# First attention of a fused network: P and V in two parts, P·V for two query tiles at once, the projection two tiles later

### What does this kernel compute?

```python
q = jnp.einsum('bhwc,cd->bhwd', y, wq).reshape(b, h * w, -1)
k = jax.nn.relu(jnp.einsum('bhwc,cd->bhwd', y, wk)).reshape(b, h * w, -1)
v = jnp.einsum('bhwc,cd->bhwd', y, wv).reshape(b, h * w, -1)
scores = jnp.einsum('bqd,bkd->bqk', q, k) * attn_scale
attn = jax.nn.softmax(scores, axis=-1)
out = jnp.einsum('bqk,bkd->bqd', attn, v).reshape(b, h, w, -1)
return jnp.einsum('bhwd,dc->bhwc', out, wo)
```

### What does the change do?

V and the turned probabilities are stored as a high F32R part and a low part (the rest). ScalarE makes all high parts, in two halves of 512 columns for each tile, and VectorE all low parts, by subtracting the high part from PSUM. The turned probabilities of two tiles lie side by side (256 columns), and the product with V is done for the pair with three F32R products for each block of keys, half of the blocks in each of two steps. ScalarE copies the result of a pair at once. The projection of tile m and its addition to the residual move from step m+3 to step m+5.

```diff
-        val = sb("b_val", [P, M, P])
+        val = Split(k, "b_val", [P, M, P], ctx)
...
-        probT = [sb(f"b_probT{i}", [P, 8, P]) for i in range(2)]
-        attT = [sb(f"b_attT{i}", [P, P]) for i in range(2)]
+
+        probT = [Split(k, f"b_probT{i}", [P, 8, 2 * P], ctx) for i in range(2)]
+        attT = [sb(f"b_attT{i}", [P, 2 * P]) for i in range(2)]
+        PAIRED = M // 2
...
+        halves = [slice(0, 4), slice(4, 8)]
+        of_tile = lambda m: slice(m % 2 * P, m % 2 * P + P)
...
-                            pe.wait_ge(t_half0, b * M + m)
-                            pe.wait_ge(t_half1, b * M + m)
+                            pe.wait_ge(t_low, (b * M + m) * 2)
...
-                    def out(m):
-                        pe.wait_ge(t_half0, b * M + m + 1)
-                        pe.wait_ge(t_half1, b * M + m + 1)
-                        if m:
-                            pe.wait_ge(o_taken, b * M + m)
-                        for kb in range(8):
-                            mm = t.matmul(OUT, val[:, kb], probT[m % 2][:, kb], start=(kb == 0), stop=(kb == 7))
-                        mm.then_inc(o_ready, 1)
+                    def out(pair, half):
+                        if half == 0:
+                            pe.wait_ge(t_low, (b * M + 2 * pair) * 2 + 4)
+                            if pair:
+                                pe.wait_ge(o_taken, b * PAIRED + pair)
+                        to = probT[pair % 2]
+                        for kb in range(half * 4, half * 4 + 4):
+                            mm = product(t, OUT, (val.hi[:, kb], val.lo[:, kb]), (to.hi[:, kb], to.lo[:, kb]),
+                                         first=(kb == 0), last=(kb == 7))
+                        if half:
+                            mm.then_inc(o_ready, 1)
...
-                        if 2 <= m:
-                            out(m - 2)
                         if 3 <= m:
-                            project(m - 3)
+                            out((m - 3) // 2, (m - 3) % 2)
+                        if 5 <= m:
+                            project(m - 5)
...
-                        project_in(b + 1, range(4))
-                    out(M - 1)
+                        project_in(b + 1, range(2))
+                    project(M - 4)
+                    if not last:
+                        project_in(b + 1, range(2, 4))
+                    project(M - 3)
+                    for half in range(2):
+                        out(PAIRED - 1, half)
+                    if not last:
+                        project_in(b + 1, range(4, 5))
                     project(M - 2)
                     if not last:
-                        project_in(b + 1, range(4, 5))
+                        project_in(b + 1, range(5, 6))
                     project(M - 1)
...
                     def take_turned(m):
-                        dve.wait_ge(t_ready, b * M + m + 1)
-                        if m >= 2:
-                            dve.wait_ge(o_ready, b * M + m - 1)
-                        v.tensor_copy(probT[m % 2][:, 0:4], TR[:, 0:4]).then_inc(t_half0, 1)
+                        if m >= 4:
+                            dve.wait_ge(o_ready, b * PAIRED + m // 2 - 1)
+                        to = probT[m // 2 % 2]
+                        for half, some in enumerate(halves):
+                            dve.wait_ge(t_high, (b * M + m) * 2 + half + 1)
+                            v.tensor_tensor(to.lo[:, some, of_tile(m)], TR[:, some], to.hi[:, some, of_tile(m)].bitcast(F32),
+                                            ALU.subtract).then_inc(t_low, 1)
...
-                        if 3 <= m:
-                            add(m - 3)
+                        if 5 <= m:
+                            add(m - 5)
...
+                    add(M - 4)
+                    add(M - 3)
                     if not last:
                         split_in(b + 1)
                     add(M - 2)
...
                     def take_turned(m):
                         act.wait_ge(t_ready, b * M + m + 1)
-                        if m >= 2:
-                            act.wait_ge(o_ready, b * M + m - 1)
-                        s.copy(probT[m % 2][:, 4:8], TR[:, 4:8]).then_inc(t_half1, 1)
...
+                        if m >= 4:
+                            act.wait_ge(o_ready, b * PAIRED + m // 2 - 1)
+                        for some in halves:
+                            s.copy(probT[m // 2 % 2].hi[:, some, of_tile(m)], TR[:, some]).then_inc(t_high, 1)
...
+                        if m == 0:
+                            take_v()
                         if 1 <= m:
                             take_turned(m - 1)
-                        if 2 <= m:
-                            take_out(m - 2)
+                        if m >= 4 and m % 2 == 0:
+                            take_out(m // 2 - 2)
```

More of the change, by code:

```diff
@@ L395, in attention0 @@
         s_ready, max_ready, prob_ready = sem("b_scores_ready"), sem("b_max_ready"), sem("b_probs_ready")
-        t_ready, t_half0, t_half1 = sem("b_turned_ready"), sem("b_turned_half0"), sem("b_turned_half1")
+        t_ready, t_high, t_low, v_high = sem("b_turned_ready"), sem("b_turned_high"), sem("b_turned_low"), sem("b_v_high")
         o_ready, o_taken, z_ready, z_added = (sem("b_out_ready"), sem("b_out_taken"), sem("b_proj_out_ready"),
@@ L401, in attention0 @@
         TR = ps[:, 4:6].rearrange("p a (b n) -> p (a b) n", n=P)
-        OUT, Z = ps[:, 6, 0:P], ps[:, 7, 0:P]
+        OUT, Z = ps[:, 6, 0:2 * P], ps[:, 7, 0:P]
+        halves = [slice(0, 4), slice(4, 8)]
+        of_tile = lambda m: slice(m % 2 * P, m % 2 * P + P)
         q_hi, q_lo = (part[:].rearrange("d (w h) -> d h w", h=H) for part in (qT.hi, qT.lo))
@@ L478, in turn @@
                         mm.then_inc(t_ready, 1)
-                    def out(m):
-                        pe.wait_ge(t_half0, b * M + m + 1)
-                        pe.wait_ge(t_half1, b * M + m + 1)
-                        if m:
-                            pe.wait_ge(o_taken, b * M + m)
-                        for kb in range(8):
-                            mm = t.matmul(OUT, val[:, kb], probT[m % 2][:, kb], start=(kb == 0), stop=(kb == 7))
-                        mm.then_inc(o_ready, 1)
+                    def out(pair, half):
[9 more added lines that the diff above has]
+                            mm.then_inc(o_ready, 1)
                     def project(m):
-                        pe.wait_ge(o_taken, b * M + m + 1)
+                        pe.wait_ge(o_taken, b * PAIRED + m // 2 + 1)
                         if m:
                             pe.wait_ge(z_added, b * M + m)
-                        t.matmul(Z, attT[m % 2][:], wo[:], start=True, stop=True).then_inc(z_ready, 1)
+                        t.matmul(Z, attT[m // 2 % 2][:, of_tile(m)], wo[:], start=True, stop=True).then_inc(z_ready, 1)
                     for m in range(M + 1):
@@ L501, in batch @@
                             turn(m - 1)
-                        if 2 <= m:
-                            out(m - 2)
                         if 3 <= m:
-                            project(m - 3)
+                            out((m - 3) // 2, (m - 3) % 2)
+                        if 5 <= m:
+                            project(m - 5)
                     if not last:
                         pe.wait_ge(rest_chain, b * 4 + 4)
-                        project_in(b + 1, range(4))
-                    out(M - 1)
+                        project_in(b + 1, range(2))
[7 more added lines that the diff above has]
+                        project_in(b + 1, range(4, 5))
                     project(M - 2)
                     if not last:
-                        project_in(b + 1, range(4, 5))
+                        project_in(b + 1, range(5, 6))
                     project(M - 1)
                     if not last:
-                        project_in(b + 1, range(5, 6))
                         pe.wait_ge(z_added, b * M + M)
@@ L564, in take_v @@
                     def take_v():
-                        for half in range(2):
-                            dve.wait_ge(v_ready, b * 2 + half + 1)
-                            v.tensor_copy(val[:, 4 * half:4 * half + 4], TR[:, 4 * half:4 * half + 4]).then_inc(v_taken, 1)
+                        for half, some in enumerate(halves):
+                            dve.wait_ge(v_high, b * 2 + half + 1)
+                            v.tensor_tensor(val.lo[:, some], TR[:, some], val.hi[:, some].bitcast(F32),
+                                            ALU.subtract).then_inc(v_taken, 1)
                     def largest(m):
@@ L638, in take_turned, with take_v, take_out @@
                         act.wait_ge(t_ready, b * M + m + 1)
-                        if m >= 2:
-                            act.wait_ge(o_ready, b * M + m - 1)
-                        s.copy(probT[m % 2][:, 4:8], TR[:, 4:8]).then_inc(t_half1, 1)
[L643 to L647, removed]
+                        if m >= 4:
```

(20 more changed lines are left out.)

### Where does the old version spend its time?

The page is one execution under the profiler, slowest core; times in us unless marked ns, Lnnn a source line. Parts: engine busy times, 40 slices in busy tenths (PEclk is TensorE's granted clock), DMA queues, the critical chain, the costliest instruction groups (busy, mean ns, idle before and its releaser), DMA issues. The chain is left out here.

```text
span 1131.5 us, 20106 instructions
## 1 busy us (share of the span) xinstructions
PE 887.4 (78%) x6569; PEld 705.0 (62%) x6570; DVE 774.6 (68%) x1839; ACT 592.8 (52%) x1274; POOL 270.9 (24%) x290
## 2 busy tenths in 40 slices
PE   3499999958175369999913688897989668999998
PEld 2377977836164269999912456565666446777775
DVE  3465667686926946666616577786868647889887
ACT  0044443434426445554502655666767557888885
POOL 1395000032300064444157772411000000000000
PEclk8799999969586569999966899898999788999999
DMA  9703000000001045565414854432430014443330
GB/s 383 309 7 113 8 0 0 1 0 1 1 1 74 1 113 152 153 151 148 119 49 126 213 156 116 111 100 77 111 75 2 1 39 125 124 109 83 93 83 19
DMA packets 57467, 100.44 MB, mean 89 GB/s; under 512 B 7730, under 2 KB 29250, under 8 KB 55992
## 3 DMA queue, kind: packets, MB, share of 16 engines
q1 hardware_dynamic: 52856, 90.30, 27.6%
q0 software_dynamic: 4544, 9.32, 3.6%
HBM read 81.76 MB, written 17.83 MB: 88 GB/s over the span
## 5 line engine op out<-in xcount | busy, mean ns | idle before, releaser
L2260 DVE TENSOR_REDUCE f_neg_max<-psum 128x1 f32<-128x128 f32 (+7 forms) x128 | 95.9, 751 | 24.6 <-PE psum L2071 23.7
L2356 ACT ACTIVATE f_prob<-psum,f_neg_max 128x128 f32<-128x128 f32 (+7 forms) x128 | 95.0, 743 | 31.3 <-DVE f_neg_max L2260 29.8
L1788 DVE TENSOR_TENSOR e_weighted_lo<-e_weighted,e_weighted_hi 128x512 fp32r<-128x512 f32 x128 | 88.5, 691 | 23.3 <-ACT e_weighted_hi L1722 17.4
L1716 ACT ACTIVATE e_hid<-psum,f_b 128x512 f32<-128x512 f32 x128 | 87.6, 690 | 31.5 <-PE psum L90 29.6
L1401 POOL DMA_INDIRECT e_x_in<-x_rows,e_gather_from x78 | 74.3, 952 | 109.9 <-PE psum L1423 56.8
L2085 PE MATMUL psum<-ident,f_prob 128*128 128x128 f32 x576 | 90.4, 286 | 12.1 <-DVE f_probT L2266 7.1
L1784 DVE TENSOR_TENSOR e_weighted<-e_hid,e_gate_all 128x512 f32<-128x512 f32 x128 | 87.6, 685 | 10.1 <-DMA e_gate_all<-gate_rows 10.1
L1722 ACT CAST e_weighted_hi<-e_weighted 128x512 fp32r<-128x512 f32 x128 | 78.4, 612 | 7.7 <-DVE e_weighted L1784 7.7
L1479 ACT ACTIVATE e_gate<-psum 128x256 f32<-128x256 f32 (+1 forms) x117 | 44.8, 383 | 71.3 <-PE psum L90 71.2
L2069 PE MATMUL psum<-f_k,f_q 128*128 128x512 f32 (+2 forms) x192 | 68.9, 418 | 14.7 <-DMA f_q<-qk_parts 14.7
L1514 DVE TENSOR_TENSOR e_hidT<-e_gate,psum 128x256 f32<-128x256 f32 (+1 forms) x117 | 48.8, 417 | 39.4 <-ACT e_gate L1479 39.0
(11 more groups left out here) (408 smaller groups left out, 2315.3 us busy)
## 6 DMA issues: line engine op xcount, KB each, us to landing
e_gate_all<-gate_rows SPq DMA_DIRECT2D x16, 1024.0 KB, 9.1
e_w_raw<-in_w SPq DMA_DIRECT2D x78, 171.0 KB
conv_xs<-in_x_rows SPq DMA_DIRECT2D x8, 1152.0 KB, 20.2
qk_parts<-y SPq DMA_DIRECT2D x32, 256.0 KB, 4.5
f_q<-qk_parts SPq DMA_DIRECT2D x32, 256.0 KB, 5.5
f_k<-qk_parts SPq DMA_DIRECT2D x20, 256.0 KB, 6.1
y_rows<-y SPq DMA_DIRECT2D x39, 128.0 KB
conv_taps<-in_taps SPq DMA_DIRECT2D x8, 512.0 KB, 20.7
```

The source lines that it names most:

```text
L1716: s.activation(hid[n % HID][:], ps[:, n % 4], ACT.Gelu, bias=k.f1_b[:, n:n + 1]).then_inc(hid_taken, 1)
L1788: v.tensor_tensor(w_lo[n % RING], weighted[n % RING][:], w_hi[n % RING].bitcast(F32), ALU.subtract).then_inc(lo_ready, 1)
L2260: v.tensor_reduce(neg_max[:, n:n + 1], sc(n), AX.X, ALU.max, negate=True).then_inc(max_ready, 1)
L2356: s.activation(prob[n % 4][:, 0:(n // HEADS + 1) * P], sc(n), ACT.Exp, bias=neg_max[:, n:n + 1], accum_out=total[:, n:n + 1]).then_inc(pro ...
```

### What were the times without the change?

| what | before |
|---|---|
| median time of three runs | 1129.46 us |
| the profiled execution's own time / span | 1133.26 us / 1131.5 us |
| first attention, about | 65 to 229 us |
| in 104 to 146 us (42 us): TensorE / VectorE / ScalarE busy | 40.22 / 27.83 / 18.56 us |
| granted TensorE clock in that stretch | 1.00 |
| one tile's product with V (L486), 16 matmul passes | 1.95 us |
| start of scores, one tile to the next (115.67 to 119.94 us) | 4.27 us |
| ScalarE waiting for the maximum (L573), 65 to 229 us | 64.0 us in 32 waits |

### What happened to the run time?

Change in run time: +4.3%.

The changed kernel takes 1177.97 us (median of 4 runs, 1175.68 to 1178.47) against 1128.76 us (4 runs, three of them those of the table of before, 1127.99 to 1132.74) for the kernel before: a ratio of 1.043, 95% interval 1.0403 to 1.0457. Slower by 49 us. The profiled span is 1176.3 us, 44.8 us more than before.

What follows compares the result with a forecast made beforehand. TensorE set the old pace; after the change a ring of VectorE and ScalarE was to bind. Losses over four batches of about 9 + 12 + 12 + 11 = 44 us, less some overlap, led to 1170 us, range 1146 to 1188.

Steps and rivals of the forecast that it cites:

- sum of 44 us: Over four batches: predicted losses of about 9 + 12 + 12 + 11 us, with some overlap taking a little back.
- the stretches within the batches: First to last maximum of a batch: some 31.6 us against 26.8, a loss of 5 us, or 8.5 with statistics.
- a ring of two engines: VectorE and ScalarE: maximum, exp, high copy, two subtractions, next maximum wait in a circle; about 4.35 us a step.
- The step of the ring: From one maximum to the next: about 4.35 us without an addition, 4.9 with one, against 4.47 in the old row.
- the statistics: VectorE's four heavy steps of 1.21 us, formerly in its idle time, are added to the ring in three of four batches.
- The first step of a batch: First to second maximum of a batch: counted among the first five steps at 4.35 us each.
- The tail between batches: Between batches, turning, two copies, two subtractions and additions in a row before the next split: 3 to 4 us more.
- additions ahead of the split: In the tail between batches, additions stand in the row before the next split; included in its 3 to 4 us.
- TensorE's saving: On TensorE, a pair of tiles takes 24 passes instead of 32, saving about 0.5 us a tile.
- the other side: ScalarE runs ahead, TensorE stays the limit, 32 tiles save 0.45 us each: 1115 us; chance of faster 0.06.

### Why was the prediction right, and where its terms were off?

The prediction was 1170 us, 1146 to 1188, slower with a chance of 0.90; measured were 1177.97 us. Its direction and its main cause hold, two of its terms were mis-sized in opposite directions. Its sum of 44 us lies near the 46.1 us that the stage lost partly by luck: the stretches within the batches were forecast some 6.5 us too long in all, the tails between them some 8.6 us too short.

**The main cause: a ring of two engines.** VectorE may not subtract the low part of tile m-1 before ScalarE has copied its high part; ScalarE copies it only after exp of tile m; exp waits for VectorE's maximum of tile m; and VectorE takes the maximum of tile m+1 only after the subtraction. This is shown: with ScalarE's copy put ahead of exp, the same instructions otherwise, the kernel took 1146.23 us instead of 1177.97, 31.7 us of the 49 lost. (It ran on another chip; against the kernel before beside it the loss is 14.9 us instead of 49.2.) In the trace the stage, from the first maximum to the last addition, loses 46.1 us, and that one swap gives 29.9 us back (211.90 to 182.02 us), 22.2 in the stretches from the first to the last maximum of each batch and 7.7 in the tails behind them. That TensorE does not set the step is shown as well: with two of the three products left out the first two stretches stayed at 30.6 and 33.8 us (30.2 and 33.8 with the change) and the time at 1178.20 us. The Trainium skill, "PSUM — Partial Sum Buffer", section "Engine vs sequencer instructions", says that the queues of ScalarE and VectorE are strictly first in, first out; the trace agrees: in one step of the changed kernel the next tile's scores were complete at 127.48 us, and VectorE, which had stood idle for 1.75 us until 127.82, took their maximum only at 129.03, after the subtraction ahead of it.

**The step of the ring** was put at 4.35 us, and 4.9 with an addition. Measured: 4.17 and 4.69 us. The sum of recorded lengths was a little too long, because VectorE's next instruction starts about 0.1 us before the recorded end of the one ahead (two subtractions of 0.69 us take 1.29, and the next maximum starts 1.21 us after the first of them). From the first to the last maximum of a batch the forecast was 5 us of loss, or 8.5 with the statistics, 30 us in all; measured were 3.5 and 6.8, 24.0 us in all. That the statistics go onto the ring almost in full was right: 33.8 against 30.2 us, 3.6 us a batch for the forecast 3.5. The first step of a batch, which the forecast put at the ring's 4.35 us like the others, took 4.18 us (2.34 before), but through V and not through the turned blocks: VectorE's low part of V waits 1.75 us for the high part, which ScalarE makes after its first exp.

**The tail between batches** is the term that was sized too small: 3 to 4 us each was the estimate, 6.3, 5.0, 5.1 and 5.7 were measured (the last one behind the fourth batch), 22.1 us in all. In batch 1 the 5.0 us divide like this. The last turning comes 1.24 us later, the ring's last turn. From there to the split of the next q it takes 3.15 us more: the split stands behind the additions of tiles 4 and 5, which the later projection moved there, so it starts 11.43 us after the last maximum instead of 7.04. Then 0.08 us are lost up to the next score product, and 0.51 us from there to the maximum, where TensorE's granted clock was lower. The prediction named additions ahead of the split, but gave them no price of their own, and did not say that each waits for a projection that TensorE makes between the projections of the next batch. What an edit to this order is worth is only half settled. With the two projections brought forward and the copy ahead of exp, the three tails between batches fell by 4.3 us in sum against the copy ahead alone (1140.69 us, not separable from 1146.23 by the times), but only 1.7 of it ahead of the next batch's scores; the rest is score products at a higher clock. The same move with the ring still closed gave 1177.26 us, no gain, and putting the split ahead of the additions gave 1176.60 us, with four additions in a row behind it; in both, the last turning of batches 1 to 3 ran at a lower clock than with the change. With the copy ahead and the projections forward the stage is still 12.5 us longer than before, 10.1 of them in the tails. What these are made of was not isolated.

**TensorE's saving and the other side.** The saving was real but smaller than the forecast 0.5 us a tile: with the copy ahead of exp, the step was 3.92 us with a projection, against 4.27 before, 0.35 us. The other course that the prediction named, ScalarE running far enough ahead for the saving to show and a time of 1115 us, did not come about in the change. With the ring cut, TensorE was busy without a gap over the last steps of batch 0 (11.57 of 11.57 us), so there the step did go back to TensorE's pace. But the first step of each batch stayed long, so that the stretches came out 1.8 us longer than before in sum, and the tails 14.4 us: in no run did the saving bring the kernel below the time of before.

### What carries over to other kernels?

When an evacuation (the copying of a result out of PSUM) is split in two parts on two engines, follow each engine's order around the loop: if the second part waits for the first, and the first stands behind something that waits for the second engine's earlier work, the step can become the sum of all of them, however idle each engine looks. Such a ring may be opened by moving one instruction, but trace the ring that the move closes: here ScalarE's copy moved ahead of exp gave back 32 us, and VectorE's maximum moved ahead of the subtractions cost 45 us more (1222.96 us), because a ring of 6.66 us through TensorE took the place of the first. And when results are delayed by more tiles, count what then stands between the last tile of a batch and the first work of the next.

### What was not expected of the hardware?

In the kernel before, the granted TensorE clock was 1.00 throughout this stage. With the change it averages 0.96, and it falls to 0.50, the lower of the two levels (1.2 GHz), for short stretches in the tails and the first steps behind them, after TensorE has stood still. With the two projections alone brought forward there was no matmul from 152 to 154 us, and the clock was 0.69 and 0.50 in the next two windows of 2 us, with a turning of 1.97 us. It does so in some tails and not in others. The changed kernel had the same 3.1 us of waiting ahead of its turning at 154.63 us, and did it in 1.09 us at full clock; in the tail before, a wait of 1.95 us was followed by a clock of 0.66 and 0.50 and a turning of 1.88 us. The Trainium skill, "TensorE: Matmul & The Clock Gate", section "What's actually happening", says that the array's clock is gated by how busy it was of late; the trace agrees in that the low stretches follow idle ones. So a gain of one or two microseconds in such a tail can vanish in the clock. Three edits gained nothing that the times show: two of the three products left out, the split put ahead of the additions, and the two projections alone brought forward. In all three the last turnings of batches 1 to 3 took 1.87 to 1.97 us, against 1.06 to 1.09 with the change. That the clock hid their gains is likely, but no run isolates it.
